# A recommender tower: pair products in quarters of TensorE's columns, tables split in place

### What does this kernel compute?

```python
e = jnp.stack([tbl_0[ids[:, 0]], ..., tbl_25[ids[:, 25]]], axis=1)   # [2048, 26, 128]
sd = jnp.einsum('bfd,bd->bf', e, dense)
ss = jnp.einsum('bfd,bgd->bfg', e, e)
pairs = ss[:, iu, ju]                        # 325 pairs above the diagonal
z = jnp.concatenate([dense, sd, pairs], axis=1)
h = jnp.concatenate([z, dense], axis=1)      # 607 features
h = jnp.maximum(h @ W_top1 + b_top1, 0.0)    # 512
h = jnp.maximum(h @ W_top2 + b_top2, 0.0)    # 256
y = h @ W_top3                               # 1
```

### Which lines change?

- For all tiles but the last a product takes one sample: 27 columns of weights, 26 moving columns, in one of four quarters of the array's columns (tile_position 0, 32, 64, 96). The last tile stays in halves, and its results lie where tables were.
- A PSUM bank holds 16 groups of four samples instead of 8, so a tile has two evictions, of up to 123 x 416; the products come in four bursts, in slots 0, 1, 3 and 5 (slots 0 and 1 for the tile before the last).
- Tables are loaded where their low parts come to lie, and are split in place, with a wait for TensorE where it still reads the whole table.
- PER_UNIT has 78 table-units in place of 76; the ring of rows has 40 places in place of 29.
- The pieces of the layers stand two slots later.
- For the last tile each of three chunks of pairs has its own semaphore; TensorE takes the chunks in turn for all four outputs of the first layer. Layers two and three wait for each input by itself.

```diff
-PER_UNIT = [9, 10, 10, 10, 10, 9, 9, 9]
+PER_UNIT = [9, 10, 10, 10, 10, 10, 10, 9]
-ROWS_RING = 29
+ROWS_RING = 40
+def bursts_at(T, m):
+    if T == TILES - 1:
+        return {0: (0, 1), 2: (2, 3)}.get(m, ())
+    if T == TILES - 2:
+        return {0: (0, 1), 1: (2, 3)}.get(m, ())
+    return {0: (0,), 1: (1,), 3: (2,), 5: (3,)}.get(m, ())
...
-for _p, _m in enumerate([1, 1, 2, 2, 3, 3, 4]):
+    for _p, (_s, _m) in enumerate([(2, 3), (2, 4), (2, 5), (2, 6), (2, 7), (3, 0), (3, 1)]):
+        PIECE_AT.setdefault((_T + _s, _m), []).append((_T, _p))
+for _p, _m in enumerate([2, 2, 2, 3, 3, 3, 4]):
...
+        with nc.sbuf_tensor("table_raw", [P, NS, CELLS, P], F32) as table_raw:
+            pass
         table_lo = sb("table_lo", [P, NS, CELLS, P], F32R)
-        gram = sb("gram", [P, 2, PAIR, COLS, GROUPS])
+        gram = sb("gram", [P, 2, COLS, GROUPS])
...
             def lower_part(k):
                 dve.wait_ge(table_hi_ready, SPLIT_ORDER.index(k) + 1)
+                if k not in SPLIT_FIRST and k < PER_UNIT[0]:
+                    dve.wait_ge(parts_used, TABLE_PARTS * (k + 1))
...
-                for k in range(BATCH):
-                    q = m * BATCH + k
-                    for half in range(QUAD // PAIR):
-                        first = half * PAIR
-                        last = nc.tensor.matmul(product[m % 2][half * HALF:half * HALF + PAIR * FIELDS,
-                                                               k * PAIR * COLS:(k + 1) * PAIR * COLS],
-                                                eT[:, T % ET_RING, q, first:first + PAIR, :].rearrange("p i f -> p (i f)"),
-                                                eT[:, T % ET_RING, q, first:first + PAIR, 1:FIELDS],
-                                                start=True, stop=True, tile_position=(0, half * HALF))
+                for q in range(n * BURST, (n + 1) * BURST):
+                    if T < TILES - 1:
+                        k = q % (BURST * bursts_in(T))
+                        for i in range(QUAD):
+                            last = nc.tensor.matmul(product[m % 2][QUARTER * i:QUARTER * i + FIELDS,
+                                                                   k * COLS:(k + 1) * COLS],
+                                                    eT[:, T % ET_RING, q, i, :], eT[:, T % ET_RING, q, i, 1:FIELDS],
+                                                    start=True, stop=True, tile_position=(0, QUARTER * i))
...
                 elif p < L1 + L2:
-                    pe.wait_ge(layer_out, PIECES * job + L1)
                     for c in range(L1):
+                        pe.wait_ge(layer_out, PIECES * job + c + 1)
...
-            for p in range(PIECES):
+            for c in range(CHUNKS):
+                pe.wait_ge(last_pairs_in[c], 16 * sum(load[3] == c for load in LOADS))
+                for p in range(L1):
+                    last = pairs_part(TILES - 1, p, c)
+                    if c == CHUNKS - 1:
+                        last.then_inc(layer_ready, 1)
+            for p in range(L1, PIECES):
                 layer(TILES - 1, p)
```

More of the change, by code:

```diff
@@ L24 @@
 GROUPS = P // QUAD
-BATCH = 8
-BATCHES = GROUPS // BATCH
+BURST = 8
+BURSTS = GROUPS // BURST
+QUARTER = P // QUAD
+USED = P - QUARTER + FIELDS
 PAIR = 2
 HALF = P // 2
-USED = HALF + PAIR * FIELDS
+LAST_USED = HALF + PAIR * FIELDS
 CHOICE = [25, 24, 23, 22, 20, 18, 13, 12, 7, 6]
-PER_UNIT = [9, 10, 10, 10, 10, 9, 9, 9]
+PER_UNIT = [9, 10, 10, 10, 10, 10, 10, 9]
 NS = len(CHOICE)
@@ L66 @@
 SPLIT_ORDER = SPLIT_FIRST + [k for k in range(NS) if k not in SPLIT_FIRST]
-GRAM_ROOMS = 3
 SLOTS = 8
@@ L108, in lots_at, with bursts_in, batches, batches_at @@
     return [n for n, at in enumerate(LOT_AT[len(lots(s))]) if at == m] if s < TILES else []
-def batches_at(m):
-    return {0: (0, 1), 2: (2, 3)}.get(m, ())
+def bursts_at(T, m):
[4 more added lines that the diff above has]
+    return {0: (0,), 1: (1,), 3: (2,), 5: (3,)}.get(m, ())
+def bursts_in(T):
+    return 2 if T < TILES - 1 else 1
+def batches(T):
+    return BURSTS // bursts_in(T)
+def batches_at(T, m):
+    return [n // bursts_in(T) for n in bursts_at(T, m) if n % bursts_in(T) == bursts_in(T) - 1]
+BATCH_LIST = [(T, m) for T in range(TILES) for m in range(batches(T))]
+FIRST_BATCH = [sum(batches(t) for t in range(T)) for T in range(TILES + 1)]
 PIECE_AT = {}
 for _T in range(TILES - 3):
-    for _p in range(PIECES - 1):
-        PIECE_AT.setdefault((_T + 2, _p + 1), []).append((_T, _p))
-    PIECE_AT.setdefault((_T + 3, 0), []).append((_T, PIECES - 1))
-for _p, _m in enumerate([1, 1, 2, 2, 3, 3, 4]):
+    for _p, (_s, _m) in enumerate([(2, 3), (2, 4), (2, 5), (2, 6), (2, 7), (3, 0), (3, 1)]):
+        PIECE_AT.setdefault((_T + _s, _m), []).append((_T, _p))
+for _p, _m in enumerate([2, 2, 2, 3, 3, 3, 4]):
     PIECE_AT.setdefault((TILES - 1, _m), []).append((TILES - 3, _p))
@@ L207, in dlrm_tower @@
         y_all = sb("y_all", [P, TILES])
[L212 to L216, removed]
+        raws = [table_raw[:, k, :, :].rearrange("p c d -> p (c d)") for k in range(NS)]
+        last_gram = table_raw[:, 0:2, :, :].rearrange("p k c d -> p (k c d)")[:, 0:PAIR * COLS * GROUPS]\
+            .rearrange("p (i g q) -> p i g q", i=PAIR, g=COLS)
         w1x = h1T[:, :, :].rearrange("p c s -> p (c s)").rearrange("p (h n) -> p h n", h=2)
@@ L246, in dlrm_tower @@
         pairs_in = [sem(f"pairs_in{i}") for i in range(4)]
+        last_pairs_in = [sem(f"last_pairs_in{c}") for c in range(CHUNKS)]
         layer_ready = sem("layer_ready")
@@ L260, in copied, with fields_of, copy_pair @@
         def copied(who, T, m):
-            last = T * BATCHES + m
-            return sum(copier(n // BATCHES, n % BATCHES) == who for n in range(last + 1))
+            return sum(copier(t, n) == who for t, n in BATCH_LIST[:FIRST_BATCH[T] + m + 1])
         def stored(T):
             return 16 * QUAD * (T // 2 + 1)
+        def fields_of(T, i):
+            if T < TILES - 1:
+                return gram[QUARTER * i:QUARTER * i + FIELDS, T % 2, :, :]
+            at = HALF * (i // PAIR) + FIELDS * (i % PAIR)
+            return last_gram[at:at + FIELDS, i % PAIR, :, :]
+        def copy_pair(T, m):
+            bank = product[m % 2]
+            if T < TILES - 1:
+                n = BURST * bursts_in(T)
+                return (gram[0:USED, T % 2, :, m * n:(m + 1) * n].rearrange("p g k -> p k g"),
+                        bank[0:USED, 0:n * COLS].rearrange("p (k g) -> p k g", k=n))
+            return (last_gram[0:LAST_USED, :, :, m * BURST:(m + 1) * BURST].rearrange("p i g k -> p k (i g)"),
+                    bank[0:LAST_USED, 0:BURST * PAIR * COLS].rearrange("p (k c) -> p k c", k=BURST))
         block = ctx.enter_context(nc.Block())
@@ L293, in store @@
                 for who in range(2):
-                    if copied(who, T, BATCHES - 1):
-                        sp.wait_ge(products_out[who], copied(who, T, BATCHES - 1))
+                    if copied(who, T, batches(T) - 1):
+                        sp.wait_ge(products_out[who], copied(who, T, batches(T) - 1))
                 cells = gram_dram[T].rearrange("(f g) (i q) -> i f g q", g=COLS, i=QUAD)
                 for i in range(QUAD if T < TILES - 1 else QUAD // 2):
-                    at = HALF * (i // PAIR) + FIELDS * (i % PAIR)
-                    sp.dma_start(cells[i], gram[at:at + FIELDS, T % 2, i % PAIR, :, :])\
-                      .then_inc(gram_stored[T % 2], 16)
+                    sp.dma_start(cells[i], fields_of(T, i)).then_inc(gram_stored[T % 2], 16)
             def bring_back(T):
                 u = T // 2
-                if T == 0:
-                    sp.wait_ge(table_lo_ready, NS)
                 if T >= 4:
@@ L312, in bring_back @@
                                  .rearrange("(f w) s -> f w s", f=fields)[:, 0:width])\
-                      .then_inc(pairs_in[T % 4], 16)
+                      .then_inc(pairs_in[T % 4] if T < TILES - 1 else last_pairs_in[c], 16)
             sp.dma_start(ids[:, 0:EARLY_IDS, :], ids_cols[:, 0:EARLY_IDS, :]).then_inc(ids_in[0], 16)
@@ L354, in _ @@
                     [(u + 1, k) for k in range(3)] if u + 1 < UNITS else []
-                cut = 2 if half else 3
+                cut = 3 if half else 4
                 for u, k in ahead[:cut]:
@@ L420, in copy_products @@
             def copy_products(T, m):
-                at = T * BATCHES + m
-                if m < 2 and T >= 2:
+                to, bank = copy_pair(T, m)
+                if 2 <= T < TILES - 1:
                     dve.wait_ge(gram_stored[T % 2], stored(T - 2))
[L424 to L428, removed]
+                dve.wait_ge(products_ready, FIRST_BATCH[T] + m + 1)
+                nc.vector.tensor_copy(to, bank).then_inc(products_out[0], 1)
             def layer(job, p):
@@ L460, in _ @@
                 for m in range(SLOTS):
-                    for n in batches_at(m):
+                    for n in batches_at(s - 1, m):
```

(79 more changed lines are left out.)

### What does the profiler show before the change?

One profiled execution on the slowest core, in us unless ns is written; L12 is line 12 of the kernel. 1 busy time (PEld: TensorE's weight loads), 2 busy tenths in 40 slices (PEclk: granted clock), 3 DMA queues, 4 the chain that ended last, 5 costly groups with the idle time before them and its releaser, 6 DMA issues.

```text
span 363.3 us, 10643 instructions
## 1 busy us (share of the span) xinstructions
PE 346.6 (95%) x4380; PEld 333.5 (92%) x4380; DVE 235.0 (65%) x738; ACT 152.4 (42%) x225; POOL 254.2 (70%) x271
## 2 busy tenths in 40 slices
PE   4999989999999999999999999999999999998876
PEld 3899888999999999999999999999999999997765
DVE  4799998666846867666756657566855767732212
ACT  1355764444353534444353544444263533342300
POOL 6777777777777777777777777777777777777000
PEclk9999999999999999999999999999999999999999
DMA  6997966565545554654645554455535553424130
GB/s 191 304 274 224 264 140 146 108 116 112 114 105 112 124 118 107 121 108 109 121 104 112 129 115 122 105 111 114 129 90 105 119 115 99 92 72 98 30 61 1
DMA packets 76443, 44.87 MB, mean 124 GB/s; under 512 B 53277, under 2 KB 70285, under 8 KB 76396
## 3 DMA queue, kind: packets, MB, share of 16 engines
q1 hardware_dynamic: 66302, 26.60, 32.5%
q0 software_dynamic: 8448, 17.32, 19.8%
q10 hardware_dynamic: 1646, 0.29, 0.5%
HBM read 38.41 MB, written 5.76 MB: 122 GB/s over the span
## 4 chain that ended last, share of the span: by engine, by line
PE 75%; DVE 8%; DMA 7%; POOL 3%; SPq 3%; issue 2%; ACT 1%; POOLq 0%; ACTq 0%
PE chosen_ps L596 16%; PE chosen_ps L598 16%; PE product L627 13%; PE layer_ps L661 11%; PE turned L609 7%; PE layer_ps L667 7%; DVE onehot L409 5%; PE layer_ps L635 3%; POOL rows L388 3%; DMA gram<-in_tbl 3%; DVE table_lo L415 2%; DMA pairs<-gram_dram 2%; PE layer_ps L672 1%; SPq L299 1%; DMA gram_dram<-gram 1%
## 5 line engine op out<-in xcount | busy, mean ns | idle before, releaser
L388 POOL DMA_INDIRECT rows<-in_tbl,ids x264 | 253.4, 960 | 81.4 <-issue 75.0
L409 DVE TENSOR_SCALAR onehot<-ids_spread,row_of 128x256 fp32r<-128x256 int32 x608 | 189.2, 380 | 4.3 <-DMA ids_spread<-in_ids_rows 4.3
L596 PE MATMUL chosen_ps<-onehot,table_hi 128*128 128x256 f32 x568 | 149.8, 299 | 1.2 <-DVE onehot L409 1.2
L598 PE MATMUL chosen_ps<-onehot,table_lo 128*128 128x256 f32 x568 | 140.4, 282 | 0.0
L596 PEld LDWEIGHTS chosen_ps<-onehot,table_hi 128*128 128x128 f32 x568 | 107.6, 190 | 2.2 <-DVE onehot L409 1.7
L598 PEld LDWEIGHTS chosen_ps<-onehot,table_lo 128*128 128x128 f32 x568 | 108.2, 191 | 0.1
L505 ACT COPY eT<-chosen_ps 128x256 f32<-128x256 f32 x76 | 48.6, 640 | 75.8 <-PE chosen_ps L598 64.3
L493 ACT COPY eT<-turned 128x512 f32<-128x512 f32 (+1 forms) x72 | 48.3, 671 | 55.6 <-PE turned L609 54.2
L524 ACT COPY gram<-product 118x416 f32<-118x416 f32 x58 | 50.0, 923 | 46.8 <-PE product L627 46.8
L438 DVE TENSOR_SCALAR h1T<-layer_ps,b 128x128 f32<-128x128 f32 x62 | 21.7, 350 | 58.5 <-PE layer_ps L661 58.5
L627 PE MATMUL product<-eT 128*54 128x52 f32 x2048 | 57.9, 214 | 1.5 <-issue 0.8
(11 more groups left out here) (31 smaller groups left out, 88.9 us busy)
## 6 DMA issues: line engine op xcount, KB each, us to landing
ids_spread<-in_ids_rows SPq DMA_DIRECT2D x76, 128.0 KB
gram_dram<-gram SPq DMA_DIRECT2D x62, 87.8 KB
rows<-in_tbl,ids POOLq DMA_INDIRECT x264, 2.9
eT<-in_tbl SPq DMA_DIRECT2D x6, 512.0 KB, 7.2
pairs<-gram_dram SPq DMA_DIRECT2D x31, 58.5 KB
gram<-in_tbl SPq DMA_DIRECT2D x3, 512.0 KB, 7.7
xT<-in_xT SPq DMA_DIRECT2D x8, 128.0 KB
w1p<-in_W_top SPq DMA_DIRECT2D x1, 702.0 KB
```

The costliest lines, as they stand in the source:

```text
L388: nc.gpsimd.indirect_dma_start(out=rows[:, at % ROWS_RING, :], out_offset=None, in_=tables[TABLE_OF[f]], in_offset=bass.IndirectOffsetOnAx ...
L409: made = nc.vector.tensor_scalar(onehot[:, at % PARTS_RING, j, :], ids_spread[:, i % IDS_RING, :], row_of[:, c:c + 1], None, ALU.is_equal)
L596: nc.tensor.matmul(chosen_ps[i % 2][:, 0:UNIT], table_hi[:, k, c, :], hot, start=(c == 0), stop=False)
L598: last = nc.tensor.matmul(chosen_ps[i % 2][:, 0:UNIT], table_lo[:, k, c, :], hot, start=False, stop=(c == CELLS - 1))
```

### How fast was the old version?

| what | value |
|---|---|
| median of three runs | 363.79 us (362.46 to 365.43) |
| the profiled execution: time, span | 365.14 us, 363.3 us |
| TensorE matmuls busy | 346.6 us (95%), 4380 records |
| TensorE weight loads busy | 333.5 us (92%) |
| VectorE busy | 235.0 us (65%) |
| ScalarE busy | 152.4 us (42%) |
| GpSimd busy | 254.2 us (70%), 264 gathers with 0.96 us each |
| granted TensorE clock | 9 tenths or more in all slices |

### What happened to the run time?

Change in run time: +2.7%.

The change makes the kernel slower: 373.41 us, median of four runs (372.2 to 376.01), against 364.09 us for the kernel before, run beside it. The ratio of the fast runs is 1.0269, with a 95% interval of 1.0227 to 1.031. The profiled execution has a span of 372.0 us against 363.3 us.

The account below looks back on a forecast made before the run. GpSimd's gathers were taken to bind by a little, TensorE some 3 us behind. Fewer gathers (-5.0 us) and the chunked end (-2.3 us) summed to -7.3 us: 357 us, range 351 to 367.

Parts of the forecast that it names:

- quarter records at 8 to 12 ns: TensorE's products in mid-kernel: 8 to 12 ns a record instead of 27, 2 to 3 us a step instead of 3.5.
- waits and the clock: TensorE, then ahead of GpSimd, may wait for rows more, at some unsized cost in the last steps; clock not mentioned.
- GpSimd ends earlier: GpSimd's gathers over the kernel: 260 instead of 264 at 1.24 us each, so it ends 5.0 us earlier.
- missing rows: TensorE at the end: 3.15 us idle in 18, claimed to be waiting for the last rows.
- The two table-units: Added TensorE work: 2 x 16 selecting matmuls, 3.8 us, less four transposes of 0.1 us: +3.4 us.
- the last pairs by chunk: Kernel's end: only the last eight records must follow the loads; about 2.3 us less of 3.5 us between two starts.

### Why was the prediction wrong?

I forecast 357 us and a kernel that is faster; it took 373.4 us and is slower. The main cause is that quarters of the columns did not shorten the products on TensorE, which binds, while the four bursts in which they come lengthen everything around them: a step's products took 3.64 us in place of 3.48 us, and what lies between them 0.51 us more. With the products put back into halves and two bursts, and all else of the change kept but the length of the ring of rows, the kernel took 362.3 us, 0.994 of before (0.990 to 0.998).

**The step that failed: quarter records at 8 to 12 ns, so 0.5 to 1.4 us saved in a step.** I counted columns: half as many streamed, four side by side in place of two. At best a burst of 64 records took 0.66 us, 10.3 ns a record, which lies in my range and would save 0.8 us a step; but TensorE was interrupted inside bursts. From tile 2 to tile 8 the mean was 0.91 us a burst, so 14.2 ns a record and 3.64 us a step, 0.16 us more than in halves. The halves had no such interruptions: all their bursts of one length took the same time within 0.01 us, but for the last tile's and one at half clock. Placed in two double bursts, the quarters were interrupted still more, and the kernel took 384.4 us. Where the long interruptions ended, a packet of instructions had landed 1.3 to 1.7 us before, 15 times out of 15, so fetching is likely behind them; what makes the short ones stays open.

Nor does the best time follow the columns. With 4 moving columns in place of 26, or 4 columns of weights in place of 27, a burst of 64 records still took 0.63 us. That fits a burst held by its instructions, 4.9 ns for each, of which quarters need twice as many; as the two were not made narrow together, it is likely and not shown.

The Trainium skill, page "TensorEngine Tiling (Array Packing)", section "Instruction Overhead", says that a matmul with one column takes as long as one with 60, and advises: "Don't take tiling factor from a dimension that's already small". The runs agree with the first: 0.63 us with 4 moving columns, 0.66 us with 26. That section of the Trainium skill puts the overhead of a matmul at about 60 cycles, an estimate of 25 ns at 2.4 GHz. Here a record came every 10.3 ns with four tiles side by side, so every 41 ns in one tile; the measured figures stand.

**Left out: what a burst costs on entering and leaving.** I gave the change from two bursts to four no price. A matmul ahead of a burst leaves 0.21 us to the next start instead of 0.12 us, and the first behind it takes 0.22 us. In halves, where no instructions are added, a burst cut in two also takes 0.14 us more by itself; four bursts in place of two made a step 0.76 us longer, and with the wait at the start the kernel went from 362.3 to 374.1 us. In the changed kernel the step is 0.67 us longer than before: 0.16 us in products, 0.21 us in selecting matmuls, 0.32 us in pieces of layers, less 0.02 us in transposes. The same page of the Trainium skill, section "Key Properties", says that a change of tiling mode drains TensorE. The longer distances at each edge of a burst agree with that in kind.

**Under-rated: waits and the clock.** I said that more waiting would come at some cost. At the start TensorE, with two of its four bursts moved behind the point, waited 3.04 us for VectorE's one-hot columns in place of 1.16 us, and the granted clock fell from 2.4 to 1.2 GHz for about 6.8 us (5.7 us of one window, and by their means of 0.85 and 0.98 some 1.1 us of its neighbours). With 12 idle matmuls put into that wait the kernel took 369.9 us, 3.5 us less. In the profiled executions 2.0 us of the gain is there at the first products of tile 1; the rest comes with fewer interruptions later and a whole clock at the end, so not all of it is the wait's. Nor does such a wait always cost clock: with 4 columns in place of 26 or 27 in two thirds of the tiles TensorE stood still there for 3.06 us, and the clock stayed at 2.4 GHz.

**Right, but off the path: GpSimd ends earlier.** Its last gather ended at 329.92 us, 6.5 us sooner (I had said 5.0). As TensorE had fallen behind, nothing waited for it. Of the 3.15 us for which TensorE had stood idle near the end of the kernel before, which I put down to missing rows, only 1.9 us were waits for rows. The two table-units that paid for this, priced at 3.4 us, were then pure cost: without them the changed kernel took 369.0 us, 4.4 us less, of which 0.7 us was there at tile 1, before the two kernels differ. With halves the same units cost nothing that shows: from the first products of tile 1 to those of tile 15 TensorE took 282.8 us, as in the kernel before, since the 1.0 us that it lost up to tile 14 came back where it had waited for rows.

**Right in size, not in place: the last pairs by chunk.** I expected 2.3 us from fewer matmuls between the first on the last pairs and the second layer. That distance hardly changed, 3.48 us to 3.24 us. The gain came ahead of it: TensorE starts 2.56 us after the loads are issued instead of 4.24 us, as it needs only the first chunk. From the last tile's first products to the end the kernel gained 3.0 us.

The sum in the profiled spans: +3.5 us up to tile 1, +7.3 us to tile 14 (3.5 us of it gone without the two table-units), +0.9 us to tile 15, -3.0 us from there: +8.7 us.

### What carries over to other kernels?

When a product is cut into smaller tiles of the array, time a burst of such pieces before counting columns: here half the columns, four side by side, saved 0.8 us a step at best, and interruptions in long rows of short instructions took more than that back. Price every place where TensorE goes from whole-array matmuls to column tiles and back (here some 0.3 to 0.4 us for each burst added), and keep such bursts few and long where, as in halves, they run through. Work is only worth moving to an engine that has shown the time for it in the trace, and work that is put behind a wait for another engine can lengthen that wait, and may cost clock as well.

### What did the runs show of the hardware?

- In four column tiles, a burst of 64 matmul records with their 64 weight loads took 0.63 us at best with 4 columns of weights or 4 moving columns, and 0.66 us with 26 and 27: 4.9 to 5.2 ns an instruction. A double burst that ran through took 1.20 us, 4.7 ns an instruction.
- A burst of column tiles between whole-array matmuls costs time of its own: in halves 32 records took 0.94 us and 64 took 1.74 us, and the matmuls at its edges took 0.09 and 0.10 us more.
- In long rows of short instructions TensorE stood still for up to 2.0 us with nothing to wait for: 11.4 us in 15 such waits, with two double bursts a step, and 4.7 us in 5 with four bursts. TensorE's instruction queue moved 50 packets where it had moved 35 with halves, and all 15 stops of more than 0.8 us in five kernels with quarters ended 1.3 to 1.7 us after such a packet had landed. That its fetches make these stops is likely, but was not tried.
- After an idle time of about 3 us at one place the granted clock of the next 5.7 us of full work was 0.50 in the changed kernel (3.04 us idle), 0.70 with two table-units fewer (3.04 us) and 1.00 with products of 4 columns in two thirds of the tiles (3.06 us); after one of 1.16 us, in the kernel before, it stayed at 1.00.
